# Moving the 4-byte code scatters of a graph kernel out of the destination stage and beside its two sparse passes

## The chip, the cores and the metric

The kernel runs on one core of one Trainium2 chip. The metric is the device time of one execution in microseconds (us), lower is better; the time before is a median over three runs.

## The reference: what is computed

Four graph layers run one after another on 100000 nodes with 128 features and 50000 edges sorted by destination. Each layer is added to its input and normalised over the features.

```python
edge_index = jnp.stack([src, dst])
x = _layernorm(x + _L0_gnn_ref(x, src, dst, edge_weight, W, b))      # x, Ax, A^2x, A^3x, concatenated, times W
x = _layernorm(x + _L1_gnn_ref(x, edge_index, edge_attr_48, ...))    # segment sum, max, mean of edge_attr; two-layer MLP
x = _layernorm(x + _L2_gnn_ref(x, edge_index, Wq, bq, ...))          # attention over the edges of each destination
x = _layernorm(x + _L3_gnn_ref(x, edge_weight, src, dst))            # (x + 3 * weighted gather by src) / 4
```

In layer 0 a sparse product is `_spmm(src, dst, w, Z)`: row `src` of the result is the sum of `w * Z[dst]` over the edges. It is applied three times.

## The kernel before, in words

Nodes are padded to 102400 and edges to 51200. A group is 512 rows as four tiles of 128 (`T = 4`), and four groups are in flight in four buffer slots (`SL = 4`). An iteration is four groups, so there are `NI = 50` iterations of nodes and `EI = 25` of edges, that is 100 edge groups. Every engine has its own instruction list, written by hand: `steps(engine, n, (stage, lag), ...)` goes over iterations and slots, and for each slot it writes the named stages one after another, a stage with lag k for the group k places back. No scheduler reorders anything. Engines wait for each other by counted semaphores; a queue is served in its written order, so an instruction that waits holds everything behind it.

The stages in the order of time:

- **preparation**: sorting of edges, index tables in SBUF (`s_q`, `s_v`, `s_src`, `d_x1`, ...), weights.
- **node stage alone**: 12 iterations of layer 0's own term, layer 1 and layer 2's skip for nodes without edges.
- **first sparse pass**: 25 iterations of the node work, and beside it one edge group per node group: GpSimd (POOL) gathers 512 rows of x with four indirect DMAs (`z_gather(0)`), VectorE (DVE) multiplies them by the edge weights (line 1672, lag 1), TensorE (PE) transposes them (`z_turn`, lag 2), DVE scans them into segment sums (line 1691), PE turns them back, SyncE (SP) stores them as Z1T and Z1E. POOL also fetches the rest of the edge payload (`pay_more`): two indirect DMAs ahead of each of 80 groups.
- **second sparse pass**: `N2 = 13` iterations of node work with two edge groups per node group (`two(z_gather(1))`), gathered from Z1E; it starts when all of Z1E is stored.
- **source stage**: third sparse product (gathers from Z2E) and the layers 0 to 2 for source rows.
- **destination stage**: for each edge group, taken from the last to the first, four gathers of X1 (`dst_gather`), then four code scatters (`v_scatter`), which write `s_v`, a 4-byte number per edge, to row `s_q` of the table VQ in HBM. PE transposes the gathered rows (`chain_b1`), multiplies by the layer-1 weights (`chain_b2`, lag 1), ACT applies the ReLU, PE does the second product (`chain_c`, lag 2) and a further transpose (`chain_d1`, lag 3).
- **attention stage and final stage**: they use `d_v`, which is VQ read back: SP waits for `placed_v` after its last store of the destination stage and loads VQ once.

What can release a gather: `z_gather` waits for the semaphore `turned`, that is for PE's transpose of the edge group four places earlier, whose buffer `gat[s]` it overwrites. `dst_gather` waits for `x1_turned` and `t2` of the group four places earlier. `v_scatter` waits for nothing of its own. Its inputs `s_q` and `s_v` are complete before the first pass, since POOL has by then gone through `prepared`.

The helper line 645 is in every POOL gather, 844 in every PE transpose, 274 in waits; the tile names tell them apart. `x_rows` appears as `in_x_rows`, `Z1E` is `ZE[0]`.

Of the kernel before, what the change touches and what calls it, by code (L numbers as in the profile page):

```python
# [29 lines left out]
SL = 4  # L30
# [10 lines left out]
def gnn_kernel(nc, x_fm, x_rows, src_g, dst_g, dnext_g, src_flat, dst_flat, w_flat, attr_fm,  # L41
               W0, b0, u, W1, b1, W2, b2, Wq, bq, Wk, bk, Wv, bv, Ws, bs, out):
    N_PAD, E_PAD = x_rows.shape[0], w_flat.shape[0]
    NI = N_PAD // (SL * G)
    EI = E_PAD // (SL * G)
# [8 lines left out]
    N2 = -(-EI // 2)  # L54
# [14 lines left out]
    with ctx:  # L69
        def sb(name, shape, dt=F32):  # L70
            return ctx.enter_context(nc.sbuf_tensor(name, shape, dt))

        def dram(name, shape, dt=F32):
            return nc.dram_tensor(name, shape, dt, kind="Internal").ap()
# [16 lines left out]
        def first_of(name):  # L91

            start = 0
            while name in AFTER:
                name, n = AFTER[name]
                start += n
            return name, start
# [4 lines left out]
        def by_slot(name):  # L102

            return name.startswith(("ld_", "st_", "gathered", "scattered"))

        def S(name, s=""):

            key = f"{first_of(name)[0]}{s if by_slot(name) else ''}"
            if key not in sems:
                sems[key] = ctx.enter_context(nc.semaphore(key))  # L110
            return sems[key]
# [18 lines left out]
        VQ = dram("VQ", [E_PAD, 1], I32)  # L130
# [37 lines left out]
        s_q, s_src, s_v, s_out, d_x1, d_out = (sb(n, [P, EC], I32) for n in (  # L168
            "s_q", "s_src", "s_v", "s_out", "d_x1", "d_out"))
# [99 lines left out]
        def at(eng, name, s, count):  # L269

            count = count + BASE.get(name, 0)
            if isinstance(count, int) and count <= 0:
                return
            eng.wait_ge(S(name, s), count if by_slot(name) else count * SL + (s + 1 - SL))
            if eng.engine == mybir.EngineType.SP:

                eng.sem_inc(S("go_sp"), 1)
# [36 lines left out]
        def half(stage, e):  # L314

            def one(i, s):
                zi = i * 2 + s // 2
                if not isinstance(i, int) or zi < EI:
                    stage(zi, (2 * s + e) % SL)
            return one  # L320

        def two(stage):

            def both(i, s):
                half(stage, 0)(i, s)
                half(stage, 1)(i, s)
            return both

        def steps(eng, n, *stages, unrolled=False, peeled=0):

            def iteration(i):
                for s in range(SL):
                    for stage, lag in stages:
                        back = (s - lag) // SL
                        if not isinstance(i, int) or 0 <= i + back < n:
                            stage(i + back, (s - lag) % SL)

            most = max(lag for _, lag in stages)  # L340
            apart = 2 if most else 1
            for i in range(apart):
                iteration(i)
            if unrolled:
                for i in range(apart, n - peeled):
                    iteration(i)
            elif n - peeled > apart:
                with eng.Fori(apart, n - peeled) as i:
                    iteration(i)
            for i in range(max(apart, n - peeled), n + -(-most // SL)):  # L350
                iteration(i)
# [14 lines left out]
        def seq(k, i):  # L366
            return i + k * EI
# [248 lines left out]
        def _(pool):  # L616
# [32 lines left out]
            def cols(table, g):  # L649
                return [table[:, g * T + t:g * T + t + 1] for t in range(T)]  # L650

            def pay_cols(word, g):
                return [pays[:, g * T + t, word:word + 1] for t in range(T)]
# [36 lines left out]
            def z_gather(k):  # L690

                def stage(i, s):
                    at(pool, "turned", s, seq(k, i))
                    g = i * SL + s
                    index = pay_cols(2 if k else 0, g)
                    gather([x_rows, ZE[0], ZE[1]][k], P, gat[s], index, S("gathered", s))
                return stage

            steps(pool, EI, (pay_more, 0), (z_gather(0), 0), unrolled=True)
            all_slots(pool, "st_z2", EI * 16)  # L700
            pool.wait_ge(S("zeroed"), 32)
            steps(pool, N2, (two(z_gather(1)), 0), unrolled=True)
            all_slots(pool, "st_z2", 2 * EI * 16)
            all_slots(pool, "st_x4", 16 * NI)

# [16 lines left out]
                at(pool, "t2", s, ci("d", i))  # L722
                gather(X1, P, gat[s], cols(d_x1, edge_group(i, s, True)), S("gathered", s))

            def v_scatter(i, s):
                g = i * SL + s
                for t, (index, rows) in enumerate(zip(cols(s_q, g), cols(s_v, g))):
                    pool.indirect_dma_start(  # L728
                        out=VQ, out_offset=bass.IndirectOffsetOnAxis(ap=index, axis=0), in_=rows, in_offset=None,
                        bounds_check=E_PAD - 1, oob_is_err=False).then_inc(S("placed_v"), 16)  # L730

            steps(pool, EI, (dst_gather, 0), (v_scatter, 0), unrolled=True)


            all_slots(pool, "st_x2_", 2 * EI * 16)
# [1228 lines left out]
```

## Time and profile before

| what | us |
|---|---|
| median of 3 runs (lowest, highest) | 7760.87 (7749.78, 7788.76) |
| the profiled execution, its own time | 7770.82 |
| its span in the profile | 7768.8 |
| first gather of the first pass | 815.1 |
| first gather of the second pass | 1834.8 |
| first gather of the source stage | 2562.1 |
| first gather of the destination stage | 3746.8 |
| first gather of the attention stage | 4886.1 |
| first gather of the final stage | 6231.5 |

Over the whole span the engines are busy like this: PE 64%, DVE 59%, ACT 35%, POOL 62%. The shares are means over stages that differ. How to read the rows further down: a timeline row gives start, length, engine, line, operation, names, how many instructions were merged and, in brackets, the idle time before it with what ended it. "issue" means that the engine waited for nothing that the profile shows. A group row gives count, busy time, the mean of one in nanoseconds (ns), then the idle time just before these instructions and what ended it. A row of windows gives each engine's busy time in a stretch, the granted TensorE clock as a share of full speed, and the share and rate of the DMA engines.

### The profile page before, as it was taken

How to read it: one execution, taken by the hardware profiler on the slowest of the kernel's cores; microseconds unless marked ns; L12 is line 12 of the kernel's file. 1: busy time of each engine (PE TensorE's matmuls, PEld its weight loads, DVE VectorE, ACT ScalarE, POOL GpSimd, SP SyncE). 2: the span in 40 equal slices, each digit the busy share in tenths (PEclk: the TensorE clock that was granted, in tenths of full speed). 3: DMA queues.
4: the chain of work that ended last, by engine and by line, in shares of the span. 5: the costliest groups of instructions: out<-in, count | busy, mean ns of one | idle time of the engine just before them, and what ended most of it. 6: DMA issues, size and time to landing. Idle time of an engine off the chain costs nothing.

```text
span 7768.8 us, 104616 instructions
## 1 busy us (share of the span) xinstructions
PE 5004.7 (64%) x26540; PEld 3470.3 (45%) x26540; DVE 4573.3 (59%) x8424; ACT 2756.7 (35%) x5600; POOL 4810.3 (62%) x4823
## 2 busy tenths in 40 slices
PE   0088788887777799999888898666666611111111
PEld 0055566665655677777544444344444401111110
DVE  8755577776666688888433333677777722222222
ACT  0044455554444344444222222566666600000000
POOL 0054566644555676666477777566666577777777
PEclk9999999998888899999899999777777755555555
DMA  0023466667888798888555555333333332222221
GB/s 15 18 79 85 127 197 196 195 196 176 212 209 209 205 258 251 252 251 253 146 151 152 151 155 147 95 95 94 96 92 95 83 64 65 66 64 65 66 66 56
DMA packets 871313, 1058.31 MB, mean 136 GB/s; under 512 B 144418, under 2 KB 505776, under 8 KB 871078
## 3 DMA queue, kind: packets, MB, share of 16 engines
q1 hardware_dynamic: 717578, 805.42, 33.9%
q0 software_dynamic: 153600, 251.49, 15.5%
q14 instruction: 100, 0.82, 0.0%
q8 instruction: 35, 0.57, 0.0%
HBM read 613.72 MB, written 454.66 MB: 138 GB/s over the span
## 4 chain that ended last, share of the span: by engine, by line
PE 28%; DVE 24%; issue 14%; POOL 14%; ACT 10%; DMA 6%; DVEq 3%; SPq 1%; ACTq 0%; POOLq 0%
PE bank L942 9%; POOL gat L645 6%; PE bank L844 5%; POOL xT L645 4%; DVE x L1662 4%; DMA xT<-in_x_fm 4%; POOL out_rows L658 3%; PE bank L928 3%; ACT x L1115 3%; DVE t L1723 2%; DVE ln3vr L1650 2%; PE bank L931 2%; ACT mbuf L1085 2%; PE bank L1035 2%; PE bank L930 2%
## 5 line engine op out<-in xcount | busy, mean ns | idle before, releaser
L844 PE MATMUL bank<-ident,gat 128*128 128x128 f32 x2400 | 463.0, 326 | 1416.0 <-DVE zT L1691 1315.9
L1085 ACT ACTIVATE mbuf<-t 128x512 f32<-128x512 f32 x500 | 315.3, 631 | 2124.0 <-DVE t L1903 1351.5
L844 PEld LDWEIGHTS bank<-ident,gat 128*128 128x128 f32 x2400 | 329.0, 169 | 1556.4 <-issue 1217.8
L942 PE MATMUL bank<-W2s,hT 128*128 128x128 f32 x6400 | 876.0, 293 | 0.0
L1672 DVE TENSOR_TENSOR gat<-gat,pays 128x512 f32<-128x512 f32 x400 | 272.3, 681 | 976.1 <-DMA gat<-X,pays 954.0
L942 PEld LDWEIGHTS bank<-W2s,hT 128*128 128x128 f32 x6400 | 797.3, 203 | 94.3 <-issue 94.3
L928 PE MATMUL bank<-x1T,W1x 128*128 128x512 f32 x1600 | 807.8, 618 | 25.5 <-ACT x1T L1077 16.3
L671 POOL DMA_INDIRECT pays<-PAY,s_q x400 | 378.4, 946 | 625.4 <-DMA PAY<-payl 338.0
L658 POOL DMA_INDIRECT out_rows<-x,d_out x400 | 455.6, 1139 | 379.9 <-ACT x L1115 283.2
L844 PE MATMUL bank<-ident,x 128*128 128x128 f32 x3200 | 505.6, 282 | 213.3 <-DVE x L1662 208.6
L645 POOL DMA_INDIRECT gat<-in_x_rows,pays x400 | 386.3, 966 | 382.0 <-PE bank L844 276.9
L645 POOL DMA_INDIRECT gat<-Z1E,pays x400 | 392.3, 981 | 334.3 <-issue 174.4
L1141 ACT ACTIVATE hT<-bank,b1u 128x512 f32<-128x512 f32 x800 | 505.7, 686 | 255.7 <-PE bank L931 252.4
L844 PEld LDWEIGHTS bank<-ident,x 128*128 128x128 f32 x3200 | 374.7, 144 | 444.3 <-DVE x L1662 410.8
L645 POOL DMA_INDIRECT gat<-Z2E,pays x400 | 384.2, 960 | 257.1 <-issue 102.2
L645 POOL DMA_INDIRECT gat<-X,d_x x400 | 395.2, 988 | 193.5 <-issue 140.8
L728 POOL DMA_INDIRECT VQ<-s_v,s_q x400 | 435.9, 1090 | 121.9 <-issue 119.7
L1691 DVE TENSOR_TENSOR_SCAN zT<-fB,zT,bank 128x512 f32<-128x512 f32 x400 | 508.2, 1271 | 1.4 <-PE bank L844 1.4
L898 PE MATMUL bank<-bias,ones 3*128 3x512 bf16 x800 | 316.5, 396 | 297.7 <-DMA xT<-in_x_fm 213.8
L645 POOL DMA_INDIRECT x<-in_x_rows,s_src x400 | 425.9, 1065 | 121.9 <-issue 121.6
L645 POOL DMA_INDIRECT gat<-X,s_src x400 | 386.0, 965 | 166.2 <-issue 165.9
L658 POOL DMA_INDIRECT out_rows<-x,s_out x400 | 400.5, 1001 | 121.8 <-issue 115.4
(342 smaller groups left out, 11923.5 us busy)
## 6 DMA issues: line engine op xcount, KB each, us to landing
X<-x SPq DMA_DIRECT2D x700, 256.0 KB, 3.3
fB<-row_s_same SPq DMA_DIRECT2D x400, 256.0 KB, 5.2
xT<-in_x_fm SPq DMA_DIRECT2D x200, 256.0 KB, 4.7
out_rows<-x SPq DMA_DIRECT2D x200, 256.0 KB
ffB<-rows_last_notlast SPq DMA_DIRECT2D x100, 512.0 KB
Z1T<-zT SPq DMA_DIRECT2D x100, 256.0 KB, 2.1
Z1E<-zE SPq DMA_DIRECT2D x100, 256.0 KB, 2.2
Z2T<-zT SPq DMA_DIRECT2D x100, 256.0 KB, 8.2
```

Of the source, the lines that this page charges most:

```text
L645: pool.indirect_dma_start(out=tile[:, t, 0:width], out_offset=None, in_=table, in_offset=bass.IndirectOffsetOnAxis(ap=index[t], axis=0)).t ...
L658: pool.indirect_dma_start(out=table, out_offset=bass.IndirectOffsetOnAxis(ap=index[t], axis=0), in_=rows[t], in_offset=None, bounds_check= ...
L671: pool.indirect_dma_start(out=pays[:, c, :], out_offset=None, in_=PAY, in_offset=bass.IndirectOffsetOnAxis(ap=s_q[:, c:c + 1], axis=0)).th ...
L728: pool.indirect_dma_start(out=VQ, out_offset=bass.IndirectOffsetOnAxis(ap=index, axis=0), in_=rows, in_offset=None, bounds_check=E_PAD - 1 ...
L844: mm = pe.transpose(dst[:, t, :], tiles[t], ident[:, :])
L898: pe.matmul(bank_[:, :, :], ones3[:, :], bias3[:, k:k + 1, :].to_broadcast([3, T, P]), start=True, stop=False, skip_group_check=True)
L928: mm = pe.matmul(bH[h][:, :, :], W1x[:, cols], x1T[s][:, :], start=True, stop=kind != "d")
L942: mm = pe.matmul(bMLP[:, t, :], hT[h][s][:, t * P:(t + 1) * P], W2s[:, h, :], start=False, stop=h == HC - 1, skip_group_check=True)
L1085: act.activation(sq[k % 3][s % 2], [bT1, t2[s], bSK, t2[s]][k][:, :, :], ACT.Square).then_inc(S(f"squared{k}", s), 1)
L1141: a = act.activation(hT[h][s][:, :], flat(bH[h]), ACT.Relu, bias=b1u[:, h:h + 1])
L1662: dve.tensor_tensor(dst[s], src(s)[:, :, :], rs[s][:, :].rearrange("p (t a) -> p t a", a=1).to_broadcast([P, T, P]), ALU.mult).then_inc(S( ...
L1691: dve.tensor_tensor_scan(zT[s][:, :], fB[s][:, :], flat(bIN), zT[s - 1][:, G - 1:G], ALU.mult, ALU.add).then_inc(S("scanned", s), 1)
```

## The change

The code scatters keep their number, their data and their table. They leave the destination stage. Those of even edge groups are issued in the first pass, each behind the gather of its own group; those of odd groups in the second pass, behind the two gathers of a node step. SP's wait for `placed_v` stays where it was.

```diff
-            steps(pool, EI, (pay_more, 0), (z_gather(0), 0), unrolled=True)
+            def v_scatter(odd):
+
+                def stage(i, s):
+                    g = i * SL + s
+                    if s % 2 != odd:
+                        return
+                    for t, (index, rows) in enumerate(zip(cols(s_q, g), cols(s_v, g))):
+                        pool.indirect_dma_start(
+                            out=VQ, out_offset=bass.IndirectOffsetOnAxis(ap=index, axis=0), in_=rows, in_offset=None,
+                            bounds_check=E_PAD - 1, oob_is_err=False).then_inc(S("placed_v"), 16)
+                return stage
+
+            steps(pool, EI, (pay_more, 0), (z_gather(0), 0), (v_scatter(0), 0), unrolled=True)
             all_slots(pool, "st_z2", EI * 16)
             pool.wait_ge(S("zeroed"), 32)
-            steps(pool, N2, (two(z_gather(1)), 0), unrolled=True)
+            steps(pool, N2, (two(z_gather(1)), 0), (two(v_scatter(1)), 0), unrolled=True)
...
-            def v_scatter(i, s):
-                g = i * SL + s
-                for t, (index, rows) in enumerate(zip(cols(s_q, g), cols(s_v, g))):
-                    pool.indirect_dma_start(
-                        out=VQ, out_offset=bass.IndirectOffsetOnAxis(ap=index, axis=0), in_=rows, in_offset=None,
-                        bounds_check=E_PAD - 1, oob_is_err=False).then_inc(S("placed_v"), 16)
-
-            steps(pool, EI, (dst_gather, 0), (v_scatter, 0), unrolled=True)
+            steps(pool, EI, (dst_gather, 0), unrolled=True)
```

POOL's list at the start of the first pass, before (`gat0` to `gat3` are the four slots' gather buffers, `pays` the payload, `x4` at a row's end is four instructions in a row):

```order
L645 DMA gat0<-in_x_rows,pays 128x128 x4
L671 DMA pays<-PAY,s_q 128x4 x2
L645 DMA gat1<-in_x_rows,pays 128x128 x4
L671 DMA pays<-PAY,s_q 128x4 x2
L645 DMA gat2<-in_x_rows,pays 128x128 x4
```

and of the change:

```order
L645 DMA gat0<-in_x_rows,pays 128x128 x4
L706 DMA VQ<-s_v,s_q 51200x1 x4
L671 DMA pays<-PAY,s_q 128x4 x2
L645 DMA gat1<-in_x_rows,pays 128x128 x4
L671 DMA pays<-PAY,s_q 128x4 x2
L645 DMA gat2<-in_x_rows,pays 128x128 x4
L706 DMA VQ<-s_v,s_q 51200x1 x4
```

Two groups are now two times four gathers, two times two payload fetches and four scatters, and the scatters of an even group stand ahead of the gathers of the odd group behind it.

POOL's list at the start of the second pass, before:

```order
L645 DMA gat0<-Z1E,pays 128x128 x4
L645 DMA gat1<-Z1E,pays 128x128 x4
L645 DMA gat2<-Z1E,pays 128x128 x4
L645 DMA gat3<-Z1E,pays 128x128 x4
L645 DMA gat0<-Z1E,pays 128x128 x4
```

and of the change:

```order
L645 DMA gat0<-Z1E,pays 128x128 x4
L645 DMA gat1<-Z1E,pays 128x128 x4
L706 DMA VQ<-s_v,s_q 51200x1 x4
L645 DMA gat2<-Z1E,pays 128x128 x4
L645 DMA gat3<-Z1E,pays 128x128 x4
L706 DMA VQ<-s_v,s_q 51200x1 x4
L645 DMA gat0<-Z1E,pays 128x128 x4
```

One node step is eight gathers, and now four scatters behind them.

POOL's list in the destination stage, before (`X1` and `d_x1` are the table and the index; the profile's rows write `X` and `d_x`):

```order
L645 DMA gat0<-X1,d_x1 128x128 x4
L728 DMA VQ<-s_v,s_q 51200x1 x4
L645 DMA gat1<-X1,d_x1 128x128 x4
L728 DMA VQ<-s_v,s_q 51200x1 x4
L645 DMA gat2<-X1,d_x1 128x128 x4
```

and of the change:

```order
L645 DMA gat0<-X1,d_x1 128x128 x4
L645 DMA gat1<-X1,d_x1 128x128 x4
L645 DMA gat2<-X1,d_x1 128x128 x4
L645 DMA gat3<-X1,d_x1 128x128 x4
L645 DMA gat0<-X1,d_x1 128x128 x4
```

Nothing is left between the gathers of one group and those of the next. The lists of the other engines are the same.

## Rows read from the trace of the kernel before

**Rows 1.** Windows of the first pass, the second pass and the destination stage:
```profile
core 0: us, PE busy (x) PEld busy (x) DVE busy (x) ACT busy (x) POOL busy (x), PEclk, DMA share, GB/s
882.00:1586.00 704.00, 626.35 (x4035) 464.14 (x4034) 518.20 (x893) 382.85 (x819) 430.89 (x450) 1.00 0.65 193
...
1834.00:2507.00 673.00, 506.36 (x3006) 395.96 (x3007) 419.42 (x678) 281.39 (x580) 392.31 (x400) 0.87 0.86 207
3806.00:4842.00 1036.00, 931.42 (x3562) 496.98 (x3561) 379.30 (x579) 258.42 (x481) 799.60 (x768) 0.94 0.53 151
```

**Rows 2.** Groups of instructions on POOL, destination stage, 3806 to 4842 us:
```profile
L728 POOL DMA_INDIRECT VQ<-s_v,s_q x384 | 420.0, 1094 | 117.0 <-issue 114.8 <-PE bank L844 2.2
L645 POOL DMA_INDIRECT gat<-X,d_x x384 | 379.6, 989 | 137.2 <-issue 136.2 <-PE bank L844 0.9
```

**Rows 3.** Timeline of POOL, one group of the destination stage:
```profile
4262.60 0.99 POOL L645 DMA_INDIRECT gat<-X,d_x  x1 [0.30 <-PE bank L844]
...
4267.67 1.79 POOL L728 DMA_INDIRECT VQ<-s_v,s_q  x1 [0.31 <-issue]
...
4273.64 0.99 POOL L645 DMA_INDIRECT gat<-X,d_x  x1 [0.30 <-issue]
```

**Rows 4.** Timeline of PE, destination stage: first transpose of groups 4, 5, 6, 8, 9, 99:
```profile
3822.43 0.66 PE L844 MATMUL bank<-ident,gat 128*128 128x128 f32 x4
...
3832.34 0.66 PE L844 MATMUL bank<-ident,gat 128*128 128x128 f32 x4
...
3842.24 0.66 PE L844 MATMUL bank<-ident,gat 128*128 128x128 f32 x4
...
3862.05 0.66 PE L844 MATMUL bank<-ident,gat 128*128 128x128 f32 x4
...
3873.64 0.66 PE L844 MATMUL bank<-ident,gat 128*128 128x128 f32 x4
...
4842.58 0.66 PE L844 MATMUL bank<-ident,gat 128*128 128x128 f32 x4
```

**Rows 5.** Waits of PE, destination stage, 3822 to 4843 us:
```profile
PE bank L844 <- DMA gat<-X,d_x: 42.4, 19, 3.3
```

**Rows 6.** Windows on either side of a change of the granted clock, destination stage:
```profile
3817.00:3864.00 47.00, 43.07 (x166) 21.02 (x164) 19.43 (x30) 13.33 (x25) 35.34 (x33) 1.00 0.51 157
3864.40:3867.60 3.20, 3.20 (x19) 3.20 (x18) 0.00 (x0) 0.00 (x0) 2.40 (x3) 0.55 0.45 135
```

**Rows 7.** Groups of instructions on POOL, first pass, 882 to 1586 us:
```profile
L645 POOL DMA_INDIRECT gat<-in_x_rows,pays x300 | 289.3, 964 | 263.1 <-PE bank L844 192.6 <-issue 70.5
L671 POOL DMA_INDIRECT pays<-PAY,s_q x150 | 141.6, 944 | 45.7 <-issue 45.7
```

**Rows 8.** Timelines of POOL and DVE, first pass: a group's last gather, its multiplication:
```profile
1120.75 1.02 POOL L645 DMA_INDIRECT gat<-in_x_rows,pays  x1 [0.30 <-issue]
...
1148.58 0.68 DVE L1672 TENSOR_TENSOR gat<-gat,pays 128x512 f32<-128x512 f32 x1
```

**Rows 9.** The tile pays: time from the issue of its indirect fetches to landing:
```profile
DMA to landing us min/median/max: 2.2/2.6/7.8
```

**Rows 10.** Groups of instructions on POOL, second pass, 1834 to 2507 us:
```profile
L645 POOL DMA_INDIRECT gat<-Z1E,pays x400 | 392.3, 981 | 334.3 <-issue 174.4 <-PE bank L844 159.9
```

**Rows 11.** Timelines of POOL and DVE, second pass, and POOL's first gather there:
```profile
1834.85 0.94 POOL L645 DMA_INDIRECT gat<-Z1E,pays  x1 [55.42 <-issue]
...
2008.86 0.94 POOL L645 DMA_INDIRECT gat<-Z1E,pays  x1 [0.30 <-issue]
...
2017.57 0.67 DVE L1672 TENSOR_TENSOR gat<-gat,pays 128x512 f32<-128x512 f32 x1
...
2026.06 0.94 POOL L645 DMA_INDIRECT gat<-Z1E,pays  x1 [5.75 <-PE bank L844]
```

**Rows 12.** Waits of DVE, second pass, 1834 to 2507 us:
```profile
DVE gat L1672 <- DMA gat<-Z1E,pays: 9.1, 4, 5.8
```

**Rows 13.** The tile VQ: shortest, median and longest scatter, first and last start:
```profile
L728 POOL DMA_INDIRECT VQ<-s_v,s_q x400: 982/1002/1979, 3752.0 to 4840.5; - x134
```

**Rows 14.** Timeline of DVE, destination stage, beside the long scatter of rows 3:
```profile
4267.35 1.28 DVE L1790 TENSOR_TENSOR_SCAN fB<-ffB,fB,zT 128x512 f32<-128x512 f32 x1
```

## The prediction, made before the changed kernel was run

> **What bounds the kernel now.** I read three stages apart, because the change only touches these. First the windows [rows 1]: in the destination stage PE is busy for 931.42 of 1036.00 us and POOL for 799.60, so PE looks like the bound. The groups of POOL's instructions correct that [rows 2]: 384 scatters and 384 gathers fill the stretch, and nearly all their idle time is "issue", 0.30 us ahead of each instruction; waits on PE come to 2.2 + 0.9 us in all. Look at one group [rows 3]: its first gather starts at 4262.60 and the next group's at 4273.64, eight instructions with nothing but 0.30 us between them. So POOL's list never waits for anybody there, it sets the pace. PE follows at nearly the same pace: from group 4 to group 99 its first transposes go from 3822.43 to 4842.58 [rows 4], 95 steps in 1020.15 us, 10.74 us each. Between groups 5 and 6 the step is 9.90 us [rows 4], with no gather to wait for; that is PE's own loop (layer-1 product, ReLU on ACT, second product). And PE waits for late gathers only 19 times, 42.4 us in all [rows 5]. The destination stage has two bounds that lie close together, POOL first and PE right behind it.
>
> In the two passes POOL is behind no one. In the first pass 300 gathers and 150 payload fetches are busy for 430.9 us, and their idle time is mostly a wait for PE's transpose, which frees the gather buffer [rows 7]. In the second pass the 400 gathers are busy for 392.3 us of 673 us [rows 10, 1]. So POOL has idle time there, and the question is whether it is enough, and how long PE and DVE can do without a late gather.
>
> **What one scatter costs on POOL.** Its median is 1.002 us, with 0.30 us ahead of it [rows 13, 2]: 1.30. The mean over the destination stage is 1.09 [rows 2], 1.39 with the 0.30. In the passes no scatter has been seen. Nearest below is a payload fetch there, 0.94 + 0.30 = 1.25 with rounding [rows 7]; nearest above is the scatter in the destination stage, taken as 1.40. I take 1.32, the median plus the 0.02 us by which the gathers of the first pass exceed the payload fetches (964 against 944 ns, rows 7), since those share the surroundings.
>
> **First pass, added.** Groups 4 to 78 have 38 even ones: 152 scatters, 152 x 1.32 = 200.6 us more on POOL. Its idle time in this stretch, 704 - 430.9 = 273 us, holds 450 x 0.30 = 135 us that is paid with each instruction; 138 us remain [rows 7, 1]. POOL is late by 200.6 - 138 = 63 us at the end of it. A late gather does not hurt at once: a group's last gather ended at 1121.77 and its multiplication began at 1148.58 [rows 8], 26.8 us later; with 2.6 us for landing, by the payload's median [rows 9], there are 24 us of lead. 63 - 24 = **39 us** later. The last 20 groups have no payload fetches, so POOL catches up there, but PE's delay stays. The 8 scatters of groups 0 to 3 fall into the wait for PE at the start. Bounds: 29 us with 1.25, 51 with 1.40.
>
> **Second pass, added.** Ahead of the last two groups' gathers stand 49 node steps of four scatters: 196 x 1.32 = 258.7 us. POOL's idle time is 334.3 us [rows 10]; without the 55.4 us ahead of the first gather [rows 11] and 399 x 0.30 = 119.7 us, 159 us remain. Late by 100 us. The lead is short here: a group's gathers ended at 2009.80 and the multiplication began at 2017.57 [rows 11], 7.8 us; DVE waited for a gather only 4 times [rows 12], so some of that is spare, at most 7.8 - 2.6 = 5 us; I take 4. 100 - 4 = **96 us** later. Bounds: 81 us (1.25, lead 5) and 115 (1.40, no lead). All that stands behind the pass on POOL (the gathers of the source stage) starts by that much later, and the other stages shift with it, with nothing of their own to absorb it.
>
> **Destination stage, removed.** 400 scatters go, and the group's four gathers at (0.99 + 0.30) x 4 = 5.2 us [rows 2] are half a PE step. Late next is PE itself. Its floor is 9.90 us; but the step from group 8 to 9, also without a wait, took 11.59 [rows 4], because the granted clock fell from 1.00 to about half after 47 us at full rate [rows 6]: 1.7 us lost each time. If that recurs about every 48 us without any waits, a step is 9.9 x (1 + 1.7/48) = 10.25; I take 10.2: 95 x (10.2 - 10.74) = **-51 us**. Ends: -42 if only the waits go [rows 5] and -80 at 9.90. The start of the stage (PE's) and VQ's reading back, which comes behind SP's last stores, stay as they are.
>
> The DMA work of the scatters goes along with them, 4 bytes a row; that the DMA engines are busier in the second pass (0.86 against 0.53, rows 1) I price at nothing: the same scatters ran beside 0.53, and if each of the 49 steps had to wait 0.5 us longer for a load it would be 25 us, inside the range.
>
> **Sum.** 39 + 96 - 51 = +84 us, ends 29 + 81 - 80 = +30 and 51 + 115 - 42 = +124. The profiled execution took 7770.82 us, 10 us above the median 7760.87; the sum is a difference, so I put it on the median: 7760.87 + 84 = **7845 us**, 7791 to 7885 by the ends.
>
> **What is known about the port.** A scatter reads SBUF, and the long one of 1.79 us [rows 3] lies over DVE's scan of 1.28 us, whose inputs `ffB` and `zT` are both in SBUF [rows 14]. The Trainium skill, "SBUF — State Buffer", section "Who interferes with whom", says that a DVE instruction with two SBUF inputs contends with a GpSimd instruction that reads SBUF, and that the second to come is blocked until the first is done. It speaks against this change, as both passes have DVE's weight multiplication and a normalisation of that kind in every group; the row of the long scatter agrees with it. By the median row the added work is the sum above; by the rule it is the last rival but one.
>
> **The rivals.**
> - *The passes hide the scatters* (faster). Place: POOL's waits for PE in the two passes; price: nothing, so -51 us remains, 7710. It decides where 348 scatters fit into 138 + 159 us of waits, 24 + 4 us of lead and the 51 us: 1.08 us each. For it: the waits are real [rows 7, 10]. Against: every indirect DMA in the trace takes 1.25 us with its 0.30. Chance 0.06.
> - *Longer scatters in the passes* (slower still). If one in four meets such a DVE instruction and takes 1.79 as in rows 3, the mean is 1.20 + 0.30 = 1.50: first pass 228 - 138 - 24 = 66, second 294 - 159 - 4 = 131, sum 66 + 131 - 51 = +146, 7907. For it: the long row. Against: only the scan is beside it there. Chance 0.08.
> - *The scatters lengthen the second pass's loop* rather than fill its gaps: every step pays its whole 5.3 us, 49 x 5.3 = 259, sum 39 + 259 - 51 = +247, 8008. For it: the lead of 7.8 us is thin. Against: the 5.75 us gap [rows 11] lies where the scatters of that step go. Chance 0.05.
>
> That the change does not do what it says is out: POOL's list has 400 scatters as before, 200 in each pass.
>
> **How the numbers follow.** The forecast case has 0.81. A measurement can tell about 0.5% from no change, 39 us here. Of the 0.81, about 0.11 lies between +30 and +39, the rest above. Faster: 0.06. Same: 0.11. Slower: 0.70 + 0.08 + 0.05 = 0.83. The range takes the ends of the sum, 11 us on the lower side for the spread between the lowest run and the median, and reaches towards the case of longer scatters: 7780 to 7905.
>
> **What would show it.** Right: in the first pass POOL's waits for PE vanish from about group 20 to 79 and return behind it; DVE waits for gathers in both passes, where it hardly did; the second pass's first gather comes at about 1874, the source stage's at 2697, the destination stage's at 3882, and the attention stage's at 4970. PE's steps in the destination stage come to 10.2 us with no wait for `gat<-X,d_x`, while POOL waits for PE. Wrong: a second pass that is not 90 to 100 us longer, or scatters there far from 1.0 us, or steps of the destination stage that stay at 10.7 although POOL waits.

## The result: 1.2% slower, and the profile after

The changed kernel takes 7859.46 us (median of 8 runs, 7851.07 to 7868.08), the kernel before 7767.64 on the same chip (8 runs as well): a ratio of 1.012 (95% interval 1.0106 to 1.0134), 92 us more. One of the 8 runs of the kernel before took 9543.11 us and is left out of the ratio; without it the median is 7767.46. The forecast had +84 us and 7845; 7 of the 14 us between 7845 and 7859 lie in the median of the kernel before, which came out at 7767.64 where the forecast started from 7760.87. The profiled execution of the change took 7866.3 us, with a span of 7864.2 where before it was 7768.8.

First where the time went. The view of the tile `gat` of the changed kernel gives POOL's gathers by stage (shortest, median and longest in ns, then the first and the last start):

```profile
L645 POOL DMA_INDIRECT gat<-in_x_rows,pays x400: 940/944/1437, 812.4 to 1833.4; - x134
...
L645 POOL DMA_INDIRECT gat<-Z1E,pays x400: 938/944/1500, 1887.3 to 2659.2; - x134
L645 POOL DMA_INDIRECT gat<-Z2E,pays x400: 938/944/1918, 2713.5 to 3845.2; - x134
L645 POOL DMA_INDIRECT gat<-X,d_x x400: 938/944/1353, 3902.9 to 4926.3; - x134
L645 POOL DMA_INDIRECT gat<-X,s_src x400: 940/947/1494, 4979.3 to 6253.1; - x134
L645 POOL DMA_INDIRECT gat<-X,pays x400: 940/949/1125, 6328.2 to 7830.9; - x134
```

The difference of two first starts is a stage's length. It went 1019.6 to 1074.9 us in the first pass (+55), 727.3 to 826.2 in the second (+99), 1184.7 to 1189.4 in the source stage (+5), 1139.3 to 1076.4 in the destination stage (-63), and by +3.5 and -1.3 us in the last two. Kernels that leave a stage alone show how far it varies by itself; further down there are seven second passes without scatters, 706.1 to 727.3 us with a mean of 718, and source stages that nothing was done to, from 1184.5 to 1190.2. So the +5 can be no more than such variation, and the second pass costs +99 against the profile before and +108 against the mean of the untouched.

**First pass.** The same 450 indirect DMAs as in [rows 7], and 152 scatters between them (groups of POOL's instructions, 884 to 1662 us):

```profile
L645 POOL DMA_INDIRECT gat<-in_x_rows,pays x300 | 290.4, 968 | 122.0 <-issue 90.5 <-PE bank L849 31.5
L706 POOL DMA_INDIRECT VQ<-s_v,s_q x152 | 157.1, 1034 | 46.3 <-issue 44.5 <-PE bank L849 1.8
L671 POOL DMA_INDIRECT pays<-PAY,s_q x150 | 147.4, 983 | 45.7 <-issue 43.9 <-PE bank L849 1.8
```

Before, POOL waited 192.6 us for PE. Now 35.1 us are put down to PE: one wait of 30.9 us at the start, and 14 gaps of the usual 0.30 us in which a transpose happened to end. After the start POOL waits for nobody, up to group 91. In place of its waits DVE waits for gathers, for which it did not wait once before (waits of DVE, same stretch: total, times, longest):

```profile
DVE gat L1677 <- DMA gat<-in_x_rows,pays: 44.3, 13, 4.7
```

One even group of POOL's timeline shows the rhythm:

```profile
1055.78 1.02 POOL L706 DMA_INDIRECT VQ<-s_v,s_q  x1 [0.30 <-issue]
1057.10 1.00 POOL L706 DMA_INDIRECT VQ<-s_v,s_q  x1 [0.30 <-issue]
1058.40 0.98 POOL L706 DMA_INDIRECT VQ<-s_v,s_q  x1 [0.30 <-issue]
1059.69 0.98 POOL L706 DMA_INDIRECT VQ<-s_v,s_q  x1 [0.30 <-issue]
1060.98 0.99 POOL L671 DMA_INDIRECT pays<-PAY,s_q  x1 [0.30 <-issue]
1062.28 0.97 POOL L671 DMA_INDIRECT pays<-PAY,s_q  x1 [0.30 <-issue]
1063.55 0.95 POOL L645 DMA_INDIRECT gat<-in_x_rows,pays  x1 [0.30 <-issue]
```

There is nothing but 0.30 us between two instructions: POOL is never ahead. The two payload fetches behind the scatters take 0.99 and 0.97 us where the others take 0.94 by the median; six of those others took 1.1 to 1.45 us. So the mean of all went from 944 to 983 ns. The multiplication of group 79 (timelines of DVE, before and after) and the first multiplication, 878.7 and 880.2 us by the tile `gat`:

```profile
1617.85 0.68 DVE L1672 TENSOR_TENSOR gat<-gat,pays 128x512 f32<-128x512 f32 x1
```

```profile
1670.26 0.68 DVE L1677 TENSOR_TENSOR gat<-gat,pays 128x512 f32<-128x512 f32 x1
```

From the first to that of group 79 it was 739.1 us and is 790.1, 51 more. From the end of group 79's last gather to its multiplication it was 26.5 us and is 3.6: the lead is used up.

**Second pass.** Groups of POOL's instructions and the waits of DVE, 1886 to 2661 us, against [rows 10, 12]:

```profile
L645 POOL DMA_INDIRECT gat<-Z1E,pays x400 | 391.0, 977 | 174.5 <-issue 170.5 <-PE bank L849 4.0
L706 POOL DMA_INDIRECT VQ<-s_v,s_q x197 | 201.6, 1024 | 60.0 <-issue 58.4 <-PE bank L849 1.5
```

```profile
DVE gat L1677 <- DMA gat<-Z1E,pays: 247.1, 89, 8.1
```

POOL's 159.9 us of waits for PE are down to 5.5, all of them in gaps of 0.30, and DVE waits for 89 groups instead of 4. POOL sets the pace from end to end: from its first gather to the end of its last it takes 772.8 us, where it was 671.2.

**Destination stage.** Groups on POOL, 3902 to 4931 us, then PE's first transposes of groups 4 and 99, against [rows 2, 4]:

```profile
L645 POOL DMA_INDIRECT gat<-X,d_x x400 | 397.7, 994 | 678.4 <-issue 603.0 <-PE bank L849 52.7 <-DVE t L1728 22.8
```

```profile
3963.74 0.66 PE L849 MATMUL bank<-ident,gat 128*128 128x128 f32 x4
...
4935.75 0.65 PE L849 MATMUL bank<-ident,gat 128*128 128x128 f32 x4
```

95 steps in 972.0 us, 10.23 each. PE waits for ACT's ReLU (76.9 us in 95 times, 0.9 at most), and never for a gather. Of the 95 steps 78 take 9.90 to 9.99 us, and 17 take 11.53 to 11.62; in each of the 17, and in no other, the granted clock is down for 3.4 us. The stretch ahead of the first of them and the drop itself (windows, as [rows 6]); PE is busy for 44.19 of 48.20 us ahead of it and works on in it:

```profile
3967.00:4015.20 48.20, 44.19 (x175) 21.93 (x174) 19.63 (x30) 13.27 (x25) 19.91 (x20) 1.00 0.51 159
4015.20:4018.60 3.40, 3.40 (x17) 3.40 (x17) 0.00 (x0) 0.06 (x1) 0.00 (x0) 0.50 0.51 167
```

The windows of the three stretches, against [rows 1]:

```profile
core 0: us, PE busy (x) PEld busy (x) DVE busy (x) ACT busy (x) POOL busy (x), PEclk, DMA share, GB/s
884.00:1662.00 778.00, 671.96 (x4167) 491.33 (x4166) 535.69 (x924) 396.89 (x847) 594.55 (x602) 0.96 0.62 181
1886.00:2661.00 775.00, 547.02 (x3048) 403.66 (x3048) 426.22 (x682) 279.16 (x585) 592.18 (x597) 0.84 0.70 182
3962.00:4936.00 974.00, 897.08 (x3521) 472.71 (x3520) 373.45 (x571) 253.52 (x476) 376.58 (x379) 0.97 0.54 160
```

In the first two the same gathers and fetches take 74 and 102 us longer. In the third POOL's busy time has halved and PE is busy for 92%. POOL now stands idle for 3.6 to 6.8 us ahead of each group's gathers (groups 8 to 99); the profile names no releaser for it ("issue").

The start of the destination stage is the part that was not foreseen. From its first gather to group 4's first transpose it took 75.6 us before (3746.8 to 3822.43) and takes 60.9 now. PE's wait for the load of `MNT` there, before and after (waits of PE, 3746 to 3823 us before, 3902 to 3964 after):

```profile
PE bank L928 <- DMA zin<-MNT: 9.2, 1, 9.2
```

```profile
PE bank L933 <- DMA zin<-MNT: 3.6, 1, 3.6
```

The load itself lasts longer, and is not issued later. The chain of work that ended last has it, before and after (start, length): 32.0 and 31.0 us behind the stage's first gather.

```profile
3778.79 8.45 DMA zin<-MNT
```

```profile
3933.92 2.82 DMA zin<-MNT
```

Over the first 61 us of the stage the mean granted clock is 0.64 before and 0.86 after; full is 2.4 GHz, and the half-clock stretches are the 1.2 GHz level.

### The profile page after: what moved, and what is told of

Read it like the earlier page. It is cut to its first block, busy times and chain, and to the rows that moved or that the text cites. A ratio compares the mean times of both kernels' runs of the same rounds, so it can differ in the third digit from the quotient of the medians.

```text
span 7864.2 us, 104616 instructions
## 1 busy us (share of the span) xinstructions
PE 5027.1 (64%) x26540; PEld 3456.0 (44%) x26540; DVE 4577.0 (58%) x8424; ACT 2750.8 (35%) x5600; POOL 4794.9 (61%) x4823
## 4 chain that ended last, share of the span: by engine, by line
PE 25%; POOL 23%; DVE 20%; issue 17%; ACT 8%; DVEq 3%; DMA 3%; POOLq 0%; ACTq 0%; SPq 0%
POOL gat L645 11%; PE bank L947 8%; POOL xT L645 4%; PE bank L849 4%; POOL out_rows L658 3%; PE bank L933 3%; ACT x L1120 3%; POOL VQ L706 3%; DVE x L1667 3%; PE bank L936 3%; PE bank L1040 2%; PE bank L935 2%; DVE t L1728 2%; DVE ln3vr L1655 2%; ACT mbuf L1090 2%
## 5 line engine op out<-in xcount | busy, mean ns | idle before, releaser
L933 PE MATMUL bank<-x1T,W1x 128*128 128x512 f32 x1600 | 851.0, 647 | 24.2 <-ACT x1T L1082 14.9
L706 POOL DMA_INDIRECT VQ<-s_v,s_q x400 | 410.8, 1027 | 121.8 <-issue 117.8
```

Source lines behind the costliest of these rows:

```text
L706: pool.indirect_dma_start(out=VQ, out_offset=bass.IndirectOffsetOnAxis(ap=index, axis=0), in_=rows, in_offset=None, bounds_check=E_PAD - 1 ...
L933: mm = pe.matmul(bH[h][:, :, :], W1x[:, cols], x1T[s][:, :], start=True, stop=kind != "d")
```

## The experiments

My theory: the change moves scatters from a stage where POOL is just the bound into two where POOL has some 138 and 159 us of waits, puts 200 x 1.3 us into each, and so makes POOL the bound of both. Rivals: only one of the passes pays; every scatter lengthens its pass, spare time or not; the scatters are longer in the passes. All experiments use one form of `v_scatter` that takes the tiles to be written for each group; the edits of the first two kernels below are written against the lines of the change; of the others only the added lines are shown, and a pass that is not shown has no scatters. `put(columns)` issues the scatters of the columns named, alone. Every kernel writes all 400 scatters once. Ratios are to the kernel before on the same chip.

```diff
+            def v_scatter(tiles):
+
+                def stage(i, s):
+                    g = i * SL + s
+                    put(g * T + t for t in tiles(g))
+                return stage
```

Stage lengths in us, from the first gathers; the step is that of the destination stage, the start its first gather to group 4's first transpose. Stages in which a kernel has added scatters are in bold.

| kernel | scatters in pass 1, pass 2, waits, destination | first pass | second pass | destination | step | start | ratio |
|---|---|---|---|---|---|---|---|
| before | 0, 0, 0, 400 | 1019.6 | 727.3 | 1139.3 | 10.74 | 75.6 | 1 |
| before again | 0, 0, 0, 400 | 1018.1 | 715.5 | 1131.4 | 10.74 | 70.4 | 1.0006 |
| the change | 200, 200, 0, 0 | **1074.9** | **826.2** | 1076.4 | 10.23 | 60.9 | 1.012 |
| first pass alone | 200, 0, 0, 200 | **1069.2** | 716.1 | 1076.3 | 10.23 | 64.2 | 0.9994 |
| second pass alone | 0, 200, 0, 200 | 1022.2 | **818.9** | 1077.2 | 10.23 | 61.8 | 1.0084 |
| 100 in the second | 0, 100, 0, 300 | 1017.1 | **699.2** | 1079.8 | 10.25 | 67.6 | 0.9925 |
| 150 in the second | 0, 150, 0, 250 | 1020.1 | **765.1** | 1083.8 | 10.25 | 70.1 | 1.0004 |
| 100 in the first | 100, 0, 0, 300 | **1018.3** | 725.4 | 1074.8 | 10.23 | 62.6 | 0.9922 |
| 100 in POOL's waits | 0, 0, 100, 300 | 1024.0 | 706.1 | 1075.5 | 10.23 | 63.3 | 0.9942 |
| burst | 48, 0, 52, 300 | **1058.9** | 716.3 | 1075.7 | 10.23 | 63.6 | 0.9974 |
| 100 in each pass | 100, 100, 0, 200 | **1017.3** | **703.0** | 1075.6 | 10.23 | 63.3 | 0.9904 |
| first five groups | 0, 0, 20, 380 | 1017.8 | 722.4 | 1134.6 | 10.80 | 66.1 | one run |

**First pass alone.** Even groups as in the change; the odd ones stay in the destination stage.

```diff
-            steps(pool, N2, (two(z_gather(1)), 0), (two(v_scatter(1)), 0), unrolled=True)
+            steps(pool, N2, (two(z_gather(1)), 0), unrolled=True)
-            steps(pool, EI, (dst_gather, 0), unrolled=True)
+            steps(pool, EI, (dst_gather, 0), (v_scatter(lambda g: range(T) if g % 2 else ()), 0), unrolled=True)
```

> Scatters of even groups in the first pass, those of odd groups stay in the destination stage; nothing added to the second pass. Theory (POOL's list sets the pace where its work exceeds PE's step): the first pass is as in the change, so the second pass's first gather comes 50 to 55 us later than before; the second pass keeps its length (first Z1E gather to first Z2E gather 727 us); in the destination stage POOL needs 2 x 5.2 + 5.5 = 15.9 us for two groups where PE needs 20.4, so PE's step is 10.2 to 10.3 as in the change. Sum +53 - 50 to - 63, about 7760, ratio 0.998 to 1.001. Rival (the two passes' costs come from one shared cause, for instance scatters that disturb PE's loads): the first pass alone costs far less or more than 53 us.

Measured: 7741.0 us, ratio 0.9994 (0.998 to 1.0009). The first pass is 49 us longer than the mean of those without scatters (1020), the destination stage as short as with all scatters gone. The two nearly cancel. With the cost of the next kernel, 101 us, the costs of the two passes add up to about that of the change (55 + 99 against the profile before), which speaks against a cause that they share.

**Second pass alone.** Odd groups as in the change; the even ones stay.

```diff
-            steps(pool, EI, (pay_more, 0), (z_gather(0), 0), (v_scatter(0), 0), unrolled=True)
+            steps(pool, EI, (pay_more, 0), (z_gather(0), 0), unrolled=True)
-            steps(pool, EI, (dst_gather, 0), unrolled=True)
+            steps(pool, EI, (dst_gather, 0), (v_scatter(lambda g: range(T) if g % 2 == 0 else ()), 0), unrolled=True)
```

> Scatters of odd groups in the second pass, those of even groups stay in the destination stage; nothing added to the first pass. Theory: first pass as before (second pass's first gather at 1835 within 5 us), second pass 99 us longer as in the change (826 us), destination stage's step 10.2 to 10.3. Sum +99 - 50 to - 63, about 7805, ratio 1.005 to 1.006. Rival (the second pass is longer because it starts with a late or colder first pass): less than 80 us longer.

Measured: 7811.21 us, ratio 1.0084 (1.0064 to 1.0104), a little above what was expected: the second pass takes 818.9 us, 101 more than the mean of the untouched. So each pass pays its own part. The two ratios show more: in both kernels 200 scatters were left in the destination stage, and its step is 10.23 all the same. The second 200 that leave it bring nothing.

**100 in the second pass**, two per node step instead of four.

```diff
+            steps(pool, N2, (two(z_gather(1)), 0), (two(v_scatter(lambda g: range(2) if g % 2 else ())), 0), unrolled=True)
...
+            steps(pool, EI, (dst_gather, 0), (v_scatter(lambda g: range(T) if g % 2 == 0 else range(2, T)), 0), unrolled=True)
```

> Only two of the four scatters of each odd group in the second pass (100 in all), the other 300 in the destination stage (four and two by turns). Theory (a capacity: POOL had 159 us of waits in the pass): 100 x 1.33 = 133 us fit, the second pass is longer by 0 to 15 us; the destination stage needs 2 x 5.2 + 6 x 1.39 = 18.7 us for two groups, still under 20.4, so its step is 10.2 to 10.4. Sum -35 to -63, 7700 to 7730, ratio 0.992 to 0.996. Rival (each scatter lengthens the pass's loop of gather, multiplication, transpose): half the scatters cost half, about 50 us more, sum about 0, ratio 0.998 to 1.000.

Measured: 7685.77 us, ratio 0.9925 (0.9903 to 0.9946). That every scatter lengthens its pass is out: 100 of them lengthen it by nothing. The pass, 699.2 us, is even shorter than all seven untouched. POOL's groups there (1827 to 2480 us):

```profile
L645 POOL DMA_INDIRECT gat<-Z1E,pays x400 | 395.2, 988 | 177.0 <-issue 171.8 <-PE bank L850 5.2
L701 POOL DMA_INDIRECT VQ<-s_v,s_q x100 | 102.4, 1024 | 30.5 <-issue 28.9 <-PE bank L850 1.5
```

POOL no longer waits for PE here either, so 100 scatters already use up its waits. More of them cost their full price, as the kernel with 150 shows.

**100 in POOL's waits.** One scatter of every group leaves the destination stage, and goes to the three places where POOL waits for the stores of a stage to end: behind the first pass, the second pass and the source stage.

```diff
+            put(range(0, 34 * T, T))
             all_slots(pool, "st_z2", EI * 16)
...
+            put(range(34 * T, 68 * T, T))
             all_slots(pool, "st_z2", 2 * EI * 16)
...
+            put(range(68 * T, EC, T))
             all_slots(pool, "st_x1_", (NI + EI) * 16)
...
+            steps(pool, EI, (dst_gather, 0), (v_scatter(lambda g: range(1, T)), 0), unrolled=True)
```

> Three of four scatters of each group stay in the destination stage, the fourth (100 in all) goes into the three places where POOL waits some 52 to 56 us for a stage to be stored: ahead of the waits behind the first pass, the second pass and the source stage, 34, 34 and 32 of them, 1.33 us each, 45 us. Theory: the waits hide them, passes and source stage keep their length; POOL needs 5.2 + 3 x 1.39 = 9.4 us per group of the destination stage, under PE's 9.9 to 10.2, so the stage is shorter by 45 to 63 us: 7700 to 7720, ratio 0.992 to 0.994. Rival (in the destination stage it is not POOL's sum that counts but the scatters' DMA work or their hold on SBUF beside DVE's scan): the step stays between 10.4 and 10.7, ratio 0.996 to 1.000.

Measured: 7704.32 us, ratio 0.9942 (0.9922 to 0.9963). The passes are untouched, and 300 scatters left in the destination stage give the step of none. The gain of the destination stage is real, and it needs only a quarter of the scatters to go. Had the scatters' DMA work or their hold on SBUF lengthened PE's step, the 300 that are left would have kept it at 10.4 to 10.7 us, so that rival is out.

**The kernel before again**, with no edit, to see how far the stages vary by themselves.

> The kernel before, unchanged, profiled beside the others. It shows how far the stages of one kernel vary from one execution to the next: the second pass, untouched in two experiments, was 716 and 706 us long there and 727 in the first profile. Theory: its second pass comes out between 700 and 730, first pass 1019 to 1025, destination stage 1139, its first transposes 74 to 77 us behind the first gather. If the second pass is above 720 again, the shorter ones belong to the changes; if it is near 706, they do not.

Measured: 7749.45 us, ratio 1.0006 (0.9997 to 1.0015). The second pass took 715.5 us where it took 727.3 in the profile before: a difference of 12 us between two executions of one kernel, to be kept in mind with every number for that pass. Not as expected, the start of the destination stage took 70.4 us (74 to 77 had been named), the stage 1131.4 (1139) and the first pass 1018.1 (1019 to 1025). The step of 10.74 came again.

**150 in the second pass**, three per node step.

```diff
+            steps(pool, N2, (two(z_gather(1)), 0), (two(v_scatter(lambda g: range(3) if g % 2 else ())), 0), unrolled=True)
...
+            steps(pool, EI, (dst_gather, 0), (v_scatter(lambda g: range(T) if g % 2 == 0 else range(3, T)), 0), unrolled=True)
```

> Three of the four scatters of each odd group in the second pass (150), the other 250 in the destination stage. Theory (capacity): 147 x 1.33 = 196 us against 159 us of waits and 4 us of lead, so the second pass is longer than an untouched one by 33 us (20 to 50), and POOL's instructions and 0.30 us each fill it; destination stage 1076 us. Sum 33 - 63 = -30, ratio 0.994 to 0.998. Rival (costs are in proportion to the scatters, 0.5 us each): +75, ratio 1.000 to 1.003. Rival (nothing until 200): 0, ratio 0.992.

Measured: 7750.35 us, ratio 1.0004 (0.9994 to 1.0013), above what I expected. The pass took 765.1 us, 47 more than the mean of the untouched, within the bounds I gave but over the value; and the destination stage with 250 left came to 1083.8 us, with a start of 70.1 like that of the kernel before. The ratio alone is what the rival, a pass that pays in proportion, had expected; the run with 100 rules it out. Between 100, 150 and 200 scatters the pass goes 699.2, 765.1, 818.9 us: 1.32 and 1.08 us for each scatter more, about POOL's price for one. In these three kernels POOL's list, from the first gather to the end of the last, takes 647.0, 712.0 and 768.0 us without one wait for PE, and 51 to 53 us follow: the pass is POOL's list and its end. The 33 us had been too few because they took the waits from the longest untouched pass: in the seven, POOL's idle time beyond 0.30 us an instruction is 139 to 157 us, 150 on the mean, and the scatters took 1.045 us here. That makes 147 x 1.345 - 150 - 4 = 44.

**100 in the first pass**, two behind each even group's gathers.

```diff
+            steps(pool, EI, (pay_more, 0), (z_gather(0), 0), (v_scatter(lambda g: range(2) if g % 2 == 0 else ()), 0), unrolled=True)
...
+            steps(pool, EI, (dst_gather, 0), (v_scatter(lambda g: range(T) if g % 2 else range(2, T)), 0), unrolled=True)
```

> Two scatters of each even group in the first pass (100), the other 300 in the destination stage. Theory (capacity): up to group 79, 76 x 1.36 = 103 us against 138 us of waits, so the first pass keeps its length (first gather to the second pass's first gather 1017 to 1027 us); destination stage 1076 us: sum -63, ratio 0.991 to 0.994. Rival (a cost for each scatter, 55/200): +27, ratio 0.995 to 0.997.

Measured: 7694.7 us, ratio 0.9922 (0.9909 to 0.9936). The first pass is as long as without them. POOL's groups (884 to 1588 us) still show waits for PE, 76.0 us of them:

```profile
L645 POOL DMA_INDIRECT gat<-in_x_rows,pays x300 | 295.3, 984 | 150.6 <-issue 80.5 <-PE bank L850 70.2
L671 POOL DMA_INDIRECT pays<-PAY,s_q x150 | 144.9, 966 | 45.7 <-issue 39.9 <-PE bank L850 5.8
L701 POOL DMA_INDIRECT VQ<-s_v,s_q x76 | 76.7, 1009 | 23.1 <-issue 23.1
```

**Burst.** 48 scatters in a row behind group 40's gathers in the first pass, the other 52 in two of POOL's waits. It measures the lead by itself.

```diff
+            def burst(i, s):
+                if i * SL + s == 40:
+                    put(range(0, 48 * T, T))
+            steps(pool, EI, (pay_more, 0), (z_gather(0), 0), (burst, 0), unrolled=True)
```

> 48 scatters in one burst behind group 40's gather in the first pass, 52 in the waits behind the second pass and the source stage, 300 in the destination stage (three a group). Theory (a lead of 24 us, then PE and DVE wait): the burst takes 48 x 1.33 = 64 us; no idle time of POOL lies in it, so the first pass is longer by 64 - 24 = 40 us (33 to 45), although 64 us are less than the 138 us of waits in the pass; the other stages as with the waits alone. Sum +40 - 63 = -23, ratio 0.996 to 0.999. Rival (only the sum over the pass counts, lateness is made good later): 0, ratio 0.992 to 0.994. Rival (no lead): +64, ratio about 1.000.

Measured: 7728.61 us, ratio 0.9974 (0.9963 to 0.9985), the first pass 1058.9 us, 39 more than the mean of the untouched. POOL's timeline: the burst's first scatter and the payload fetch behind the last one.

```profile
1229.58 1.02 POOL L701 DMA_INDIRECT VQ<-s_v,s_q  x1 [0.30 <-issue]
...
1293.13 0.99 POOL L671 DMA_INDIRECT pays<-PAY,s_q  x1 [0.30 <-issue]
```

63.55 us of scatters, and 39 us of delay: 24 to 25 us of lead, as the prediction worked out from [rows 8, 9]. From the first multiplication to that of group 79, a stretch that the untouched first passes cover in 736.8 to 741.3 us, it is 777.6, which bounds the lead at 23 and 27 us. Behind the burst POOL still stands idle for 129 us beyond 0.30 an instruction in this pass, and the delay is not made good.

**100 in each pass**: the two halves together, 200 left in the destination stage.

```diff
+            steps(pool, EI, (pay_more, 0), (z_gather(0), 0), (v_scatter(lambda g: range(2) if g % 2 == 0 else ()), 0), unrolled=True)
...
+            steps(pool, N2, (two(z_gather(1)), 0), (two(v_scatter(lambda g: range(2) if g % 2 else ())), 0), unrolled=True)
...
+            steps(pool, EI, (dst_gather, 0), (v_scatter(lambda g: range(2, T)), 0), unrolled=True)
```

> 100 scatters in the first pass (two behind every even group's gathers), 100 in the second (two per node step), 200 left in the destination stage. Theory (a pass hides what fits its waits, and the destination stage is PE's as soon as a quarter of its scatters is gone): both passes take what they take without scatters, 1015 to 1027 us and 695 to 730; the step of the destination stage is 10.2 as with 300 left, so the second hundred buys nothing more: ratio 0.990 to 0.994. Second pass by itself: if two scatters a step really shorten it, it comes to 700 us or less again; if the 699 us of the run with 100 there was only the spread between runs, anywhere from 706 to 727. Rival (every scatter that leaves is worth the same): 200 gone gives twice the gain of 100, ratio 0.985.

Measured: 7690.39 us, ratio 0.9904 (0.9882 to 0.9926), with both passes as long as without scatters. It does not double the gain of 100: the destination stage has nothing more to give. This interval and those of the two kernels with 100 in one pass overlap, so which of the three is the fastest is open; all three are faster than both kernels of the case. The second pass, 703.0 us, missed the 700 that I had named, but lies below all seven untouched again.

**First five groups.** Only the 20 scatters of the first five groups leave the destination stage, for POOL's wait ahead of it.

```diff
+            put(range(5 * T))
             all_slots(pool, "st_x1_", (NI + EI) * 16)
...
+            steps(pool, EI, (dst_gather, 0), (v_scatter(lambda g: range(T) if g > 4 else ()), 0), unrolled=True)
```

> Only the 20 scatters of the first five groups leave the destination stage, for POOL's wait ahead of it. Theory A (the scatters between the first gathers are what lengthens the start of the stage): from the stage's first gather to group 4's first transpose 60 to 65 us, where 70 to 76 are needed with all scatters; the step stays at 10.74. Theory B (the start is the half clock and PE's wait for a load, whatever POOL does): 70 to 76 us. Passes untouched: 1018 to 1027 and 706 to 730 us.

Measured: a start of 66.1 us, between what the two theories named, one execution. The wait itself answers more clearly (waits of PE, 3745 to 3826 us):

```profile
PE bank L935 <- DMA zin<-MNT: 3.5, 1, 3.5
```

Over the twelve profiles the wait is 8.0 to 9.2 us in three (before, before again, 150 in the second), with a mean clock of 0.64 to 0.72 in the first 61 us of the stage; in the other nine it is 3.5 to 5.4 us, with 0.72 to 0.86. So in this one execution 20 scatters less at the start bring the wait down by some 5 us, and the step is 10.80, near the 10.74 of the kernel before. But the number of scatters there is not all of it: the kernel with 100 in the second pass has four behind the first group and two behind the next, one more than that with 150, and waits 5.4 us. The rest of the shorter start goes with less half clock; whether that is a cause or follows from the shorter wait no run shows, and it stays open.

## Why the prediction was near, and where it was not

- **What bounds the stages: right.** In the destination stage POOL set the pace and PE stood right behind it. "Never waits" was a little too strong: some 20 us of POOL's idle time there, from group 4 on, went beyond 0.30 us an instruction. With 100, 150, 200 or 400 scatters gone the step is 10.23 to 10.25 us, and PE waits for no gather from group 4 on. The two parts of the forecast step are there as well: 9.90 to 9.99 us at full clock, and some 1.6 us more in each of the 17 steps with a drop of the clock.
- **First pass, +39: too small.** It is 51 us from the first multiplication to that of group 79, at the upper end of the bounds (51), and 55 over the whole stage; the 4 us ahead of the first multiplication did not come again in the kernel with that pass alone (49 over the stage). The mis-sized term is POOL's work: the forecast had 766 us of it in the stretch (430.9 + 135 + 200.6), the groups above show 594.9 busy and 183.1 in gaps of 0.30, 778. The scatters took 1034 ns, not 1020, and the payload fetches 983, not 944. POOL was thus late by 74 us, not 63. The lead of 24 us stands: 74 - 51 = 23 by these rows, and 24 to 25 in the burst. POOL's waits vanished at once, not from group 20 on, and came back late, from group 92 on (11.8 us in four waits). PE's delay stayed, as forecast: from group 79's multiplication to the last it is 186.0 us in both kernels. (The lower bound of 29 us is 28 by its own terms, 152 x 1.25 - 138 - 24.)
- **Second pass, +96: right in size.** +99 against the profile that the sum was made on, +101 in the kernel with that pass alone against the mean of the untouched. POOL's list is 772.8 us long where 771 were forecast (392.3 + 119.7 + 258.7). The 159 us of waits were those of one execution in which the pass was at its longest; the untouched passes vary by 21 us, so that a hit within 3 us is in part luck.
- **Destination stage, -51: too small.** The steps brought 95 x (10.23 - 10.74) = -48, near the term. The other -15 is the start of the stage, of which the prediction said that it stays as it is; that sentence was wrong. Against the kernel before again the stage gains 55 us, 10 of them at the start. Of the start some 5 us are a shorter wait for the load of `MNT`; that the scatters between the first gathers hold that load up rests on the one execution with 20 of them moved, and the rest stays open.
- **The sum came out near by luck in part, because two misses cancel:** 16 us too little in the first pass (+55 for +39) against 12 us too little gain in the destination stage. The first gathers show it: they came at 1887.3, 2713.5, 3902.9 and 4979.3 where 1874, 2697, 3882 and 4970 had been named, too late by 13, 17, 21 and then 9 us (POOL's first gather of all came 3 us earlier than before).
- **Longer scatters: the mechanism is there, the price was wrong.** See the last section: 31 of the 400 scatters were stretched, by 11 us in all, and the longest took 1.51 us, not 1.79.
- **The passes hide the scatters: right for half of them.** 100 in either pass cost nothing; 200 are what does not fit. By waits and lead (138 + 24 and 159 + 4 us, at 1.32 each) some 120 fit into the stretch ahead of group 79 and as many into the second pass.

## What to carry to other kernels

Idle time of an engine that issues DMAs is a budget: count its waits for others, without the gap that each instruction pays, add the lead of what it fetches, and divide by the price of an instruction; here it gave about 120 scatters for each pass, 100 were free in either, and in the second pass each one beyond 100 cost 1.1 to 1.3 us, its whole price. (In the first pass no run has between 100 and 200.) A stage with two bounds close together is relieved by moving the few instructions that bring the first under the second, here 100 of 400 (fewer, spread over the stage, were not run); all further ones only load the place that they go to. Before moving work, look for the engine's waits at the ends of stages as well, where 100 scatters went without touching a pass.

## What the runs showed of the hardware

**A scatter waits for a DVE instruction that reads two SBUF tiles.** POOL's and DVE's timelines of the change, first pass:

```profile
1013.70 0.69 DVE L1667 TENSOR_TENSOR x<-t,ln2rs 128x512 f32<-128x512 f32 x1
1013.78 1.50 POOL L706 DMA_INDIRECT VQ<-s_v,s_q  x1 [0.30 <-issue]
```

```profile
1079.61 0.69 DVE L1667 TENSOR_TENSOR x<-t,ln2rs 128x512 f32<-128x512 f32 x1
1079.95 1.20 POOL L706 DMA_INDIRECT VQ<-s_v,s_q  x1 [0.30 <-issue]
```

Both scatters end 0.85 to 0.89 us after the DVE instruction ends, as the long one of before ended 0.83 us after its scan [rows 3, 14]. In the two passes 31 scatters take over 1.15 us, and every one of them starts while an `x<-t,ln2rs` (17) or a `gat<-gat,pays` (14) runs, whose inputs are all in SBUF. Of the 194 that start during another DVE instruction, with `bank` (PSUM) among its inputs or with one input alone, none does. Of the 31 that start 0.3 us or more before the end of such a pair, 29 take over 1.1 us; the two others start within 0.03 us of the DVE instruction. The tile `VQ` as a whole:

```profile
L706 POOL DMA_INDIRECT VQ<-s_v,s_q x400: 982/1002/1512, 817.4 to 2664.3; - x134
```

The Trainium skill, "SBUF — State Buffer", section "Who interferes with whom", says that in such a pair the second to come is blocked until the first is done; these rows agree with it, but for the two scatters that start within 0.03 us. What the prediction got wrong is how often and how long: 31 of 400 instead of one in four, and a delay that was at most the length of the DVE instruction, 0.69 us here, 1.28 in the destination stage, so that the scatters there had cost 1.09 us on the mean [rows 2] and cost 1.03 in the passes.

**The second pass is shortest with 100 scatters in it.** 699.2 and 703.0 us, against 706.1 to 727.3 without any. PE's wait for the loads of `xT` is 124.4 us in the kernel before again and 112.6 with 100 scatters (waits of PE, 1829 to 2497 and 1827 to 2480 us):

```profile
PE bank L898 <- DMA xT<-in_x_fm: 124.4, 25, 7.8
```

```profile
PE bank L904 <- DMA xT<-in_x_fm: 112.6, 40, 6.7
```

Over the seven passes without scatters this wait is 116 to 133 us, least in the shortest pass; with 100 scatters it is 112.6 and 114.0, only 2 to 4 us under the least. Gathers that POOL issues at an even pace may leave the loads more room; no run tells that apart from chance between executions, and it stays open.
